# Triangular inverse of a gated delta rule: block-diagonal 128-column tiles replaced by 64-column tiles on quarters of the array

**Profile.** The page is one execution under the profiler, slowest core; times in us unless marked ns, Lnnn a source line. Parts: engine busy times, 40 slices in busy tenths (PEclk is TensorE's granted clock), DMA queues, the critical chain, the costliest instruction groups (busy, mean ns, idle before and its releaser), DMA issues.

```text
span 918.1 us, 23949 instructions; the slowest of 8 cores (905.5 to 918.1 us)
## 1 busy us (share of the span) xinstructions
PE 800.0 (87%) x9542; PEld 645.8 (70%) x9542; DVE 569.3 (62%) x1099; ACT 510.0 (56%) x914; POOL 484.1 (53%) x461
## 2 busy tenths in 40 slices
PE   5799999999999999955788888888888888888875
PEld 3389888888988888733576666666666666666665
DVE  2566555566555432245577788767778767878841
ACT  2555444454444222222467776767776767776755
POOL 4465455455455221225675676666657666666630
PEclk9759999999999999677799999999999999999998
DMA  7500000000000000000324323142331324221121
GB/s 194 148 0 1 2 2 2 1 2 2 2 2 1 1 2 1 1 1 1 113 66 106 99 76 94 48 133 70 98 114 47 93 68 137 72 73 42 48 77 29
DMA packets 42791, 47.46 MB, mean 52 GB/s; under 512 B 16954, under 2 KB 28216, under 8 KB 41912
## 3 DMA queue, kind: packets, MB, share of 16 engines
q1 hardware_dynamic: 41480, 44.35, 17.8%
q10 hardware_dynamic: 1200, 1.57, 0.6%
HBM read 21.26 MB, written 0.26 MB: 23 GB/s over the span
## 4 chain that ended last, share of the span: by engine, by line
PE 57%; DVE 14%; ACT 13%; issue 11%; SPq 2%; DMA 1%; POOL 1%; ACTq 0%; DVEq 0%; POOLq 0%
PE banks L169 46%; PE banks L179 11%; ACT arena L1191 4%; DVE arena L1317 3%; DVE arena L1310 3%; DVE arena L1336 3%; ACT arena L1219 2%; ACT arena L1235 2%; DVE arena L1324 2%; ACT arena L1227 2%; DMA arena<-in_g_norm_weight 1%; DVE arena L1299 1%; SPq L290 1%; ACT arena L1266 1%; DVE arena L747 1%
## 5 line engine op out<-in xcount | busy, mean ns | idle before, releaser
L169 PE MATMUL banks<-arena 64*32 64x64 f32 (+5 forms) x8646 | 704.5, 270 | 88.9 <-DVE arena L1336 36.5
L169 PEld LDWEIGHTS banks<-arena 64*32 64x32 f32 (+3 forms) x8646 | 545.7, 147 | 217.9 <-issue 114.2
L1435 POOL TENSOR_TENSOR arena<-arena 128x1024 f32<-128x1024 f32 x48 | 113.7, 2369 | 139.0 <-DVE arena L1310 139.0
L179 PE MATMUL banks<-arena 128*128 128x128 f32 x896 | 134.7, 288 | 26.8 <-POOL arena L1442 14.4
L179 PEld LDWEIGHTS banks<-arena 128*128 128x128 f32 x896 | 109.6, 149 | 51.9 <-issue 43.9
L854 POOL TENSOR_TENSOR arena<-arena 128x128 f32<-128x128 f32 x96 | 57.4, 601 | 106.2 <-DVE arena L747 105.7
L1442 POOL TENSOR_TENSOR arena<-arena 128x1024 f32<-128x1024 f32 x48 | 90.2, 1902 | 34.5 <-DVE arena L265 34.5
L747 DVE SCALAR_TENSOR_TENSOR arena<-banks,arena 128x128 f32<-128x128 f32 x192 | 66.3, 349 | 40.7 <-ACT arena L654 31.8
L1299 DVE TENSOR_TENSOR arena<-banks,arena 128x1024 f32<-128x1024 f32 x48 | 58.8, 1225 | 29.8 <-PE banks L169 28.3
L694 ACT ACTIVATE arena<-banks 128x512 f32<-128x512 f32 x48 | 29.9, 624 | 68.0 <-PE banks L169 68.0
L1310 DVE TENSOR_TENSOR arena<-banks,arena 128x512 f32<-128x512 f32 x96 | 61.7, 685 | 0.8
(11 more groups left out here) (109 smaller groups left out, 760.8 us busy)
## 6 DMA issues: line engine op xcount, KB each, us to landing
arena<-arena SPq DMA_DIRECT2D x144, 128.0 KB, 2.4
arena<-in_Wqkv SPq DMA_DIRECT2D x6, 1536.0 KB, 6.1
arena<-arena SPq DMA_DIRECT2D x84, 64.0 KB, 2.1
arena<-in_Wo SPq DMA_DIRECT2D x6, 512.0 KB
arena<-in_W SPq DMA_DIRECT2D x6, 341.0 KB
arena<-in_Wv ACTq DMA_DIRECT2D x1, 768.0 KB, 11.1
arena<-in_Wg SPq DMA_DIRECT2D x1, 768.0 KB, 8.2
arena<-in_Wo SPq DMA_DIRECT2D x1, 768.0 KB, 8.1
```

The lines of the kernel that those rows point to most:

```text
L169: return e.matmul(o, lhsT, rhs, start=start, stop=stop, skip_group_check=True)
L179: return e.transpose(o, i, mat["ident"][0:n, 0:n])
L1435: e.tensor_tensor(T1, T1, T2[i], ALU.add).then_inc(sg(f"g_rope{i}"), 1)
```

**Timings so far.**

| what | us |
|---|---|
| median of 3 runs | 916.37 |
| lowest and highest | 915.53, 917.90 |
| span of the profiled execution, slowest core | 918.1 |
| spans of the 8 cores | 905.5 to 918.1 |
| TensorE matmuls busy in that span | 800.0 (87%) |
| VectorE, ScalarE, GpSimd busy | 569.3, 510.0, 484.1 |
| share of TensorE in the chain that ended last | 57% |

**Computes.**

```python
# x: (8, 512, 128); one sequence per core
x = x + gated_delta_net(layernorm(x))      # 12 heads, DK 64, DV 128: the changed part
for i in range(6):                         # unchanged
    x = attn_layer(shift_tokens(x)) + x    # 16 heads of 64, window 32
    x = ffn_layer(shift_tokens(x)) + x

# gated_delta_net: q, k, v = silu(conv4(h @ W)), q and k l2-normed; beta, gk are gates of h
def step(S, inp):
    qt, kt, vt, bt, gt = inp
    S = S * exp(gt)
    delta = (vt - einsum('bhk,bhkv->bhv', kt, S)) * bt
    S = S + einsum('bhk,bhv->bhkv', kt, delta)
    return S, einsum('bhk,bhkv->bhv', qt, S)
# then o is normed, gated with silu(h @ Wg) and multiplied with Wo
```

**Patch.** The blocks of the inverse are kept side by side on the partitions (chunk 0 on partitions 0 to 63, chunk 1 on 64 to 127), in 64 columns, without the zero blocks. Each 128x128 product becomes two 64x64 products, on the two diagonal quarters of the array, and writes to its own half of the partitions. The masks, copies and buffers have half the columns, the level-0 transpose is a product with the identity, the fills with zeros are gone, and in the TensorE order several of the calls that use quarters stand next to each other.

```diff
--- before.py
+++ after.py
@@ -62,7 +62,7 @@
     i64, j64 = np.arange(CHUNK)[:, None], np.arange(CHUNK)[None, :]
     level = [(i64 >> (lv + 1) == j64 >> (lv + 1)) & ((i64 >> lv) & 1 == 1) & ((j64 >> lv) & 1 == 0) | (i64 == j64) for lv in range(LEVELS)]
     small = np.tile(np.stack([np.asarray(v, np.float32) for v in (i64 <= j64, i64 < j64, i64 > j64, i64 == j64)], 1), (2, 1, 1))
-    level = np.tile(np.stack([np.asarray(v, np.float32) for v in [level[0].T] + level], 1), (2, 1, 2))
+    level = np.tile(np.stack([np.asarray(v, np.float32) for v in [level[0].T] + level], 1), (2, 1, 1))
     freq_at = np.arange(0, DH, 2, dtype=np.float32)
     inv_freq = (np.float32(1.0) / np.float32(10000.0) ** (freq_at / np.float32(DH))).astype(np.float32)
     t = np.arange(SEQ, dtype=np.float32)
@@ -196,7 +196,7 @@
         shared_mark = arena.at
 
 
-        small, levels = arena.take(4, CHUNK), arena.take(1 + LEVELS, TILE)
+        small, levels = arena.take(4, CHUNK), arena.take(1 + LEVELS, CHUNK)
         upto64, later64, ident64 = small[:, 0, :], small[:, 2, :], small[:, 3, :]
         level0_turned, level_of = levels[:, 0, :], levels[:, 1:, :]
         xn = arena.take(HALO + SEQ)
@@ -225,9 +225,9 @@
         KD_buf = arena.ring(4, GRP, GDK)
         MB_buf, DT2_buf, NP_buf = arena.ring(1, GRP, 2, CHUNK), arena.ring(2, GRP, 2, CHUNK), arena.ring(4, GRP, 2, CHUNK)
 
-        QM_buf = arena.ring(3, GRP, TILE)
-        TR_buf = arena.ring(3, 2 * GRP * TILE + CHUNK // 2)
-        YH_buf = {lv: arena.ring(1, GRP, TILE) for lv in range(1, LEVELS)}
+        QM_buf = arena.ring(3, GRP, CHUNK)
+        TR_buf = arena.ring(3, 2 * GRP * CHUNK + CHUNK // 2)
+        YH_buf = {lv: arena.ring(1, GRP, CHUNK) for lv in range(1, LEVELS)}
         V_buf, RHS_buf, U_buf = arena.ring(3, GRP, GDV), arena.ring(2, GRP, GDV), arena.ring(2, GRP, GDV)
         SG_buf, OSQ_buf, OG_buf, OT_buf = arena.ring(2, GRP, GDV), arena.ring(1, GRP, GDV), arena.ring(2, GRP, GDV), arena.ring(2, GRP, P)
         ss_buf, so_buf, qkc_buf, kdc_buf = arena.ring(2, 2 * GRP), arena.ring(2, GRP), arena.ring(2, 2, 2 * GRP), arena.ring(2, GRP)
@@ -313,15 +313,10 @@
             for g in range(NGRP):
                 e.memset(S_buf[g], 0.0)
 
-            for v in QM_buf + TR_buf + [y for lv in YH_buf for y in YH_buf[lv]]:
-                m = e.memset(v, 0.0)
-            m.then_inc(sg("zeros"), 1)
-            e.wait_ge(sg("zeros"), 1)
-            e.wait_ge(sg("ld_mats"), 16)
-
+            e.wait_ge(sg("ld_small"), 32)
             for lv in YH_buf:
                 for y in YH_buf[lv]:
-                    e.tensor_copy(right(y, lv), bc_at(right(mat["ident"].unsqueeze(1), lv)[:, 0], 1, GRP))
+                    e.tensor_copy(right(y, lv), bc_at(right(ident64.unsqueeze(1), lv)[:, 0], 1, GRP))
             e.wait_ge(sg("gk"), 2)
             e.tensor_copy(gk_r, by_group(gk)).then_inc(sg("gk_r"), 1)
             e.wait_ge(sg("gate_act"), 6)
@@ -452,10 +447,10 @@
             return flat(v[:, 2 * k:2 * k + 2, :])
 
         def t_of(i):
-            return of(TR_buf, i)[:, 0:GRP * TILE].rearrange("p (r n) -> p r n", r=GRP)
+            return of(TR_buf, i)[:, 0:GRP * CHUNK].rearrange("p (r n) -> p r n", r=GRP)
 
         def r_of(i):
-            return of(TR_buf, i)[:, GRP * TILE:2 * GRP * TILE].rearrange("p (r n) -> p r n", r=GRP)
+            return of(TR_buf, i)[:, GRP * CHUNK:2 * GRP * CHUNK].rearrange("p (r n) -> p r n", r=GRP)
 
         def conv_bank(k):
             return 5 * (k % 2)
@@ -541,10 +536,11 @@
                 freed(e, NITEM, banks)
                 after(e, "v_qm" if lv == 0 else "v_t1" if lv == 1 else f"a_e{lv - 1}", i)
                 for r in range(GRP):
-                    if lv:
-                        m = mm(e, psum[:, 3, r * 64:(r + 1) * 64], QM[:, r, :], left(T, lv)[:, r])
-                    else:
-                        m = turn(e, psum[:, 3, r * TILE:(r + 1) * TILE], QM[:, r, :])
+                    for q in range(2):
+                        if lv:
+                            m = mm(e, psum[halves(q), 3, r * 32:(r + 1) * 32], QM[halves(q), r, :], left(T, lv)[halves(q), r])
+                        else:
+                            m = mm(e, psum[halves(q), 3, r * 64:(r + 1) * 64], QM[halves(q), r, :], ident64[halves(q)])
                 m.then_inc(sg(f"p_y{lv}"), 1)
 
         def level_tr(e, i, lv, *banks):
@@ -556,9 +552,10 @@
                 if lv == 1:
                     after(e, "g_r1", i)
                 for r in range(GRP):
-                    if lv < LEVELS - 1:
-                        mm(e, psum[:, 4, r * 64:(r + 1) * 64], R[:, r, :], left(YH, lv)[:, r])
-                    m = mm(e, psum[:, 4, (GRP + r) * 64:(GRP + r + 1) * 64], YH[:, r, :], right(R, lv)[:, r])
+                    for q in range(2 if lv < LEVELS - 1 else 0):
+                        mm(e, psum[halves(q), 4, r * 32:(r + 1) * 32], R[halves(q), r, :], left(YH, lv)[halves(q), r])
+                    for q in range(2):
+                        m = mm(e, psum[halves(q), 4, (GRP + r) * 32:(GRP + r + 1) * 32], YH[halves(q), r, :], right(R, lv)[halves(q), r])
                 m.then_inc(sg(f"p_w{lv}"), 1)
 
         def state_before(e, i, q):
@@ -586,7 +583,7 @@
                 for hp in range(2):
                     for par in range(2):
                         r = 2 * par + hp
-                        m = mm(e, psum[halves(q), 6 + par, hp * GDV:(hp + 1) * GDV], R[halves(q), r, halves(q)], RHS[halves(q), r, :])
+                        m = mm(e, psum[halves(q), 6 + par, hp * GDV:(hp + 1) * GDV], R[halves(q), r, :], RHS[halves(q), r, :])
                 m.then_inc(sg("p_u"), 1)
 
         def output_pe(e, i, q, *banks):
@@ -688,13 +685,13 @@
                 if lv < LEVELS - 1:
 
                     w = 1 << lv
-                    step = GRP * TILE + w
-                    to = of(TR_buf, i)[:, 0:2 * step].rearrange("p (a x) -> p a x", a=2)[:, :, 0:GRP * TILE]
+                    step = GRP * CHUNK + w
+                    to = of(TR_buf, i)[:, 0:2 * step].rearrange("p (a x) -> p a x", a=2)[:, :, 0:GRP * CHUNK]
                     to = to.rearrange("p a (m two w) -> p a m two w", two=2, w=w)[:, :, :, 0, :]
-                    e.activation(to, psum[:, 4, :].rearrange("p (a m w) -> p a m w", a=2, w=w), ACT.Copy).then_inc(sg(f"a_e{lv}"), 1)
+                    e.activation(to, psum[:, 4, 0:256].rearrange("p (a m w) -> p a m w", a=2, w=w), ACT.Copy).then_inc(sg(f"a_e{lv}"), 1)
                 else:
 
-                    e.activation(right(r_of(i), lv), psum[:, 4, 256:512].rearrange("p (r m w) -> p r m w", r=GRP, w=1 << lv), ACT.Copy).then_inc(sg(f"a_e{lv}"), 1)
+                    e.activation(right(r_of(i), lv), psum[:, 4, 128:256].rearrange("p (r m w) -> p r m w", r=GRP, w=1 << lv), ACT.Copy).then_inc(sg(f"a_e{lv}"), 1)
 
         def silu_v(e, i, *banks):
             if there(i):
@@ -783,23 +780,21 @@
                 freed(e, NITEM, banks)
                 after(e, "p_y0", i)
                 after(e, f"p_y{LEVELS - 1}", i - len(TR_buf))
-                e.tensor_tensor(t_of(i), psum[:, 3, :].rearrange("p (r n) -> p r n", r=GRP), bc_at(level_of[:, 0, :], 1, GRP), ALU.mult).then_inc(sg("v_t1"), 1)
+                e.tensor_tensor(t_of(i), psum[:, 3, 0:256].rearrange("p (r n) -> p r n", r=GRP), bc_at(level_of[:, 0, :], 1, GRP), ALU.mult).then_inc(sg("v_t1"), 1)
 
         def unit_minus(e, i, *banks):
             if there(i):
                 after(e, "v_np", i)
                 after(e, f"p_y{LEVELS - 1}", i - len(QM_buf))
                 after(e, "g_r1", i - len(QM_buf))
-                for z in range(2):
-                    m = e.tensor_tensor(of(QM_buf, i)[halves(z), :, halves(z)], bc_at(ident64[halves(z)], 1, GRP), of(NP_buf, i)[halves(z), :, 1, :], ALU.subtract)
-                m.then_inc(sg("v_qm"), 1)
+                e.tensor_tensor(of(QM_buf, i), bc_at(ident64, 1, GRP), of(NP_buf, i)[:, :, 1, :], ALU.subtract).then_inc(sg("v_qm"), 1)
 
         def mask_y(e, i, lv, *banks):
             if there(i):
                 freed(e, NITEM, banks)
                 after(e, f"p_y{lv}", i)
                 after(e, f"p_w{lv}", i - len(YH_buf[lv]))
-                e.tensor_tensor(left(of(YH_buf[lv], i), lv), psum[:, 3, 0:256].rearrange("p (r m w) -> p r m w", r=GRP, w=1 << lv),
+                e.tensor_tensor(left(of(YH_buf[lv], i), lv), psum[:, 3, 0:128].rearrange("p (r m w) -> p r m w", r=GRP, w=1 << lv),
                                 bc_at(left(level_of[:, lv:lv + 1, :], lv)[:, 0], 1, GRP), ALU.mult).then_inc(sg(f"v_h{lv}"), 1)
 
         def rhs_dve(e, i, q, *banks):
@@ -1463,38 +1458,38 @@
         def delta_pe(e):
             for n in range(NITEM + 8):
                 output_pe(e, n - 5, 1)
+                level_y(e, n - 3, 3, [("v_h5", n - 4), ("v_h2", n - 3)])
+                level_tr(e, n - 4, 5, [("a_e2", n - 3), ("a_e4", n - 4)])
                 project_unit(e, n, 0, [("v_taps", n - 1, 14)])
```

(22 more changed lines are left out.)

**Estimate beforehand.** TensorE was taken to bound the recurrent stage. From 916.4 us, 66 us less for the level products and 16 us back as waits gave 866 us, 8 times in 10 between 838 and 892 us.

**Effect.** New time over old: 1.0351, so slower.

| what | before | after |
|---|---|---|
| median, us | 916.57 (6 runs) | 958.91 (6 runs) |
| lowest and highest, us | 915.53, 973.78 | 943.58, 992.83 |
| ratio, 95% interval | | 1.0351 (1.029 to 1.0411) |
| spans of the 8 cores in the profiled execution, us | 905.5 to 918.1 | 923.2 to 957.1 |
| granted clock by core, mean of the span | 0.948 to 0.968 | 0.856 to 0.902 |

The kernel is slower by 3.5%, where 866 us had been forecast. The ratio leaves out executions in which one die ran at a lower clock than the other; the medians do not.

The account below looks back on a forecast made before the run.

Parts of the forecast that it names:

- What bounds the stage: Recurrent stage, 40 to 413 us: TensorE, busy 353.74 of 373 us, sets its time; the other engines have slack.
- The cost of a quarter record: Level products as 64x64 matmuls: 37 ns a record, estimated between 12 and 44 ns, so 99 us for 2688 records.
- The 66 us of the sum: Level products in the recurrent stage: 66 us less TensorE time, from 165.1 us to 99 us.
- The regrouping removes no product: TensorE's call order: the regrouping takes away no product; it got no term in the sum.
- VectorE and ScalarE have slack: Recurrent stage: VectorE (191.17 of 373 us) and ScalarE (158.94) have slack; halved masks and copies only shorten their work.
- 16 us back for waits in the chain of levels: Serial product, mask, product, copy over six levels, and pipeline ends: some 16 us of the saving return as waits.
- The other side: Quarter products overlap no better than other 64x64 ones: 86 ns a record, 231 us, kernel 982 us; chance of slower 0.04.

**Why the prediction was wrong.**

**The main cause.** The new order of TensorE's calls costs about 80 us, and the quarter products save only about half of that. With the quarter products in the old order the kernel took 875.5 us (0.9504 of before); the whole change took 958.9 us (1.0351); the new order with the old whole-array products took 985.4 us (1.0636). So the order costs 83 us between the medians (78 us by these ratios to the kernel before), and the quarter products in the old order save 41 us (45 us by the ratio).

The cost comes in two parts. The order sets calls that share a PSUM bank next to each other, so that TensorE waits on a mask, a gate or a copy in between (1.39, 0.82, 0.69 and 0.46 us in a steady iteration): at full clock an iteration takes 25.50 us instead of 22.70 us. And the granted clock of the stage (40 to 400 us) falls from 0.94-0.97 to 0.74-0.83, by core, where such an iteration takes longer (32.70 us at 0.74 on core 0). The clock is the larger part: with whole-array products put into the four waits it came back to 0.96-0.98 and the kernel took 897.3 us, 62 us less (52 us by the ratios). That the order and the clock cost this much is measured; that these four waits are all that lowers the clock is not, as is said under what stays open.

**What bounds the stage: right.** TensorE was said to set it. In the kernel before it is busy 27.14 us of an iteration of 27.30 us. With the quarter products in the old order it is 22.54 of 22.70 us, so all of its saving of 4.6 us arrived there.

**The cost of a quarter record: right.** 37 ns was estimated, as a value between records of larger and smaller tiles. In the old order it was 101.8/2688 = 38 ns. Those records bounded it only between 12 and 44 ns, so that it came this near is partly luck. The 66 us of the sum was a little large: the products of levels 1 to 5 fell from 161.9 to 101.8 us on core 0, by 60 us. With the calls in the old order the time fell by 41.5 us, where the sum has 50. Of what was lost on the way, 8 us stand in the other 64x64 group, which went from 96.4 to 104.4 us, and the clock from 40 to 90 us was lower (0.60 to 0.70 by core, 0.72 to 0.89 before). The Trainium skill, "TensorEngine Tiling (Array Packing)", section "Theoretical Speedup", gives up to a factor of 2 for dimensions of at most 64. The trace agrees: a call of 8 records of 128x64, at 1.00 us in the kernel before, became 16 of 64x32 in 0.65 us, its first and last fill included.

**The failed step: "The regrouping removes no product."** That was true, and it was the reason for giving the new order of TensorE's calls no term in the sum, where it cost 83 us. Its place in the sum was not in the products but between them. In the old list four calls stood between the left products of levels 2 and 5: the turning of q and k, a solve, a projection and the tokens of v. In the new list none does, and both use bank 3; the second has to wait for VectorE's mask of the first. That one wait was 1.39 us, though the mask itself had become shorter (0.28 us instead of 0.42 us). With this one call moved back the kernel took 934.6 us, 24 us less than the whole change, between medians of overlapping ranges; averaged over the cores the spans do not overlap (903 to 923 us and 935 to 955 us).

**"VectorE and ScalarE have slack": true and no help.** They are busy for about half of the stage (VectorE 191.17 and ScalarE 158.94 of 373 us before), but a handover is paid by latency: TensorE waits 1.39 us for a mask of 0.28 us, which stands in VectorE's list behind other calls. The forecast put 16 us back for waits in the chain of levels. In the old order a steady iteration has 0.16 us of idle time; in the new one TensorE is idle for 3.5 us of it.

**The clock was no term at all.** The trace of before had it at 1.00 through the steady part of the stage (core 0, 90 to 360 us), and nothing was allowed for its fall. Filling the four waits with whole-array products that nobody reads brought the stage back to 0.96-0.98 and the kernel to 897.3 us, 62 us under the changed kernel. The Trainium skill, "TensorE: Matmul & The Clock Gate", section "A second HAM failure mode: psum-queue depth-cycling", tells of a kernel whose short idle times between groups of matmuls, at a cycle through PSUM, make the clock swing between its two levels. The trace agrees: full until 216 us, 0.50 from 218 to 220 us behind waits of 0.69 and 1.39 us, full again at 222 us.

**The other side was named for the wrong reason.** The rival was that quarters do not overlap, at 86 ns a record. They overlap, at 38 ns. The kernel ended slower by another way, which had no price, and that it came near the rival's 982 us is chance.

**What stays open.** Whether the clock follows idle time or how little of the array is at work was not separated, and the runs show signs of both. The new order with whole-array products, which has about the same waits, kept 0.85 to 0.97. The quarter products in the old order lost clock from 40 to 90 us with no more idle time than before (4.0 and 4.8 us; 0.70 and 0.88), and had 1.00 from 90 to 300 us; the kernel with the waits filled was idle for 6.9 us of that early stretch, at 1.00. And a list with four of the moved calls put back ran at 0.56 for 35 us while TensorE was 97% busy. It was not tried to put whole-array products elsewhere than in the waits.

Nor is it settled how much of the 83 us is due to the four waits. With three of them gone or nearly so after four calls were put back (the one of 0.8 us on the output gate stayed, and one of 0.9 us came up) the kernel still took 921.4 us, 46 us more than in the old order. What the neighbouring projections and the other calls that were still in their new places cost was not measured.

**What to carry to other kernels.**

When TensorE's list is rearranged, go through the pairs of calls that have become neighbours and ask which share a bank: such a pair can cost the whole latency of the engine in between, whatever that engine's mean load (here 1.39 us for a mask of 0.28 us). Price a change of order and a change of shape apart, and time them apart; here one added 83 us and the other took off 41 us. Where the products get smaller, look at the granted clock of the stretch as a term of its own. Whole-array work in the waits brought it back in this kernel.

**What the runs showed of the hardware.**

- Adding work made the kernel faster: 48.6 us of products whose results are never read took it from 958.9 to 897.3 us, with the clock of the stage back from 0.74-0.83 to 0.96-0.98.
- Behind waits of 0.69 and 1.39 us, with quarter products around them, the clock fell to 0.50; one iteration, with 3.5 us of idle time, ran at 1.00 and took 25.50 us, the one before it, with 3.3 us, at 0.74 and took 32.70 us. In the kernel with whole-array products and about the same waits, an iteration of 31.0 us ran at 1.00.
- At a lower clock the engine looks busier. The slowest core had 328.07 us of busy time in 360 us at 0.74, and did 4432 records; core 0 had 321.42 us at 0.82 and did 4572.
- The loss differs by core in one execution (0.74 to 0.83), for the same program: the spans of the cores lie from 923.2 to 957.1 us, where before they lay within 905.5 to 918.1 us. The metric takes the slowest.
